# A decoder layer on one core: TensorE's waits in front of the column scores and of the pairs of row scores

## The chip, the cores and the metric

One Trainium2 chip, of which the kernel uses one core. The time is what the device takes for one execution, in microseconds (us), as the median over several runs. Durations of single instructions come from one profiled execution. The engines are named TensorE (PE; its weight loads have a row of their own, PEld), VectorE (DVE), ScalarE (ACT), GpSimd (POOL) and SyncE (SP, which issues the DMAs).

## What is computed

The reference is a decoder layer on x of shape 8 x 256 x 128 (8 batches, 256 tokens, width 128) with 16 heads of width 8 in each attention:

```python
x = x + self_attention(layernorm(x), ...)            # rotary q and k, causal, 256 keys
x = x + cross_attention(layernorm(x), ctx, ctx, w)   # 1601 keys, log(w) added to the scores
x = x + mixture(layernorm(x), ...)                   # 8 experts of 256 hidden units, best 2 of 8

scores = einsum('bhqd,bhkd->bhqk', Q, K) / sqrt(8) + log(w + 1e-20)[:, None, None, :]
attn = softmax(scores, axis=-1)
out = einsum('bhqk,bhkd->bhqd', attn, V)
```

## The kernel before, in words

The program has four stages, one after the other: projections and norms for the self attention, the self attention, the cross attention, and the experts. The change touches the TensorE programs of the two attentions. The cross attention takes most of the time and is described here; the self attention is built in the same way with 8 units for each batch.

**Two sets of scores.** The softmax subtracts a row maximum, and both orders of the scores are needed. *Row scores* have 128 queries on the partitions and keys along the free axis; only their maximum over the keys is wanted (`scores_rows`, matmuls at L1245, for the last 65 keys at L1251; `row_max` on VectorE, L1408 and L1411). The maxima are split into three bf16 parts by GpSimd, turned by TensorE (`turn_maxima`, L1259), copied out by VectorE (L1424) and put as extra rows into the query operand by a DMA. *Column scores* have 128 keys on the partitions and 256 queries along the free axis, with the maximum already taken off in the matmul (`scores_columns`, L1298, written to the PSUM tile S). ScalarE exponentiates them from S (L1371) into x_probs, and TensorE multiplies those with the values (`values`, L1274, into the PSUM tile U).

**Units.** Four heads form a group, so there are 4 groups for each batch, 32 in all. The 1601 keys make 13 key tiles (KT = 13), and one key tile of one group is a unit: 52 units for a batch, 416 in all. A group has XA = 26 row score jobs: 24 of 128 x 512 and two of 128 x 260. They come in pairs: the two of a pair read partitions 0 to 50 and 64 to 114 of the operands. In a usual unit `cross_ring` gives two row jobs, always such a pair, for the group two ahead. In the first batch the first 13 units have three row jobs, later ones two or three; in the last two groups of the last batch there are none.

**The ring.** Row scores and some other short results go through a ring of three PSUM banks. Use number n has bank n mod 3. TensorE counts `filled` up when a bank is written, VectorE counts `drained` up when it has read it. Use n may be written when `drained >= n - 2`, which says that the use three before has been read. The other users of the ring are: "maxima" (the turned maxima; key tile 9 of a usual group), "sums" (the group's weighted sums turned back, L617; key tile 3; VectorE then runs a reciprocal L645 and a product L647), and, once for a batch, "turn" (key tile 5, L628; VectorE L656) and "output" (key tile 7, L637; VectorE L666).

**The order on TensorE,** in unit u: the column scores of u; the row jobs of u; the values of u - 1; then the other ring jobs of u. Each engine runs its instructions in the order of its program. Before the change these waits stand there:

- `scores_columns` waits for `exped >= u - 1` (counted over all units): ScalarE has read unit u - 2 out of the half of S that is now written. Before it, TensorE has already run `values` of u - 2, which waits for the same value of the same semaphore. The only exception is the tail, the last two groups of the last batch: there the column scores of u + 1 come before the values of u - 1.
- Each row job waits for `drained >= use - 2` for its own bank.

In the self attention the column scores (L878) have the same wait, again after `values` of u - 2, in all 64 units but the first two.

Of the kernel before, what the change touches and what calls it, by code (L numbers as in the profile page):

```python
# [43 lines left out]
G = 4  # L44
# [673 lines left out]
def self_attention_stage(nc, io, scr, ring, S4, U, x, v_all, bo, stacks, operands, mask, next_stacks,  # L718
                         ident, identb, context, queries):
    with ExitStack() as ctx:  # L720
# [24 lines left out]
        def base(b, first):  # L745

            return SA + 1 + CH if first else (b - 1) * SRING + SA + 1 + SRING - 3
# [4 lines left out]
        with nc.Block() as block:  # L752
# [65 lines left out]
            def _(pe):  # L818
# [46 lines left out]
                def batch(b, s, half, first, last):  # L865
                    n0, rb = b * SU, (SA + 1 + CH if first else SA + 1 + SRING - 3)
                    use, k = base(b, first), 0
                    for u in range(SU):
                        g, kt = u // 2, u % 2
                        if u == 0:  # L870
                            pe.wait_ge(load_in[s], (half + 1) * 16 * NL)
                            pe.wait_ge(m_in[s], (half + 1) * 32)
                        if not (first and u < 2):
                            pe.wait_ge(exped, n0 + u - 1)
                        w = T - kt * P
                        rows = slice(0, 2 * (PROWS + MP))
                        for j in range(2):
                            pe.matmul(S[:, u % 2, j, 0:2 * w],  # L878
                                      kb[s][rows, 2 * g + j, kt * P:(kt + 1) * P],
                                      qb[s][rows, :, 2 * g + j, kt * P:T],  # L880
                                      start=True, stop=False, skip_group_check=True)
                            mm = pe.matmul(  # L882
                                S[:, u % 2, j, 0:2 * w].rearrange("p (c q) -> p c q", c=2)[:, :, 0:P],
                                identb[:], mask[:, 1, 0:2, :], start=False, stop=True,
                                skip_group_check=True)
                        mm.then_inc(scored, 1)
                        if u == 0 and not first:
                            values(n0 - 1, SU - 1, 1 - s, None)
                        for kind, a in self_ring(u, first, last):
                            r = (rb + k) % 3  # L890
                            if kind == "scores":
                                if a == 0:
                                    pe.wait_ge(load_in[1 - s], (half + (1 + s)) * 16 * NL)
                                scores_rows(use + k, r, 1 - s, a, True)
                            elif kind == "maxima":
                                turn_maxima(use + k, r, (b + 2) * 4)
                            elif kind == "context keys":
                                context.tensor_keys(pe, filled, drained, use + k, ring[r], s, half, a)
                            elif kind == "context values":
                                context.tensor_values(pe, filled, drained, use + k, ring[r], s, a)  # L900
                            elif kind == "sums":
                                beside = None
                                if u == 1:
                                    last_sums = use + k
                                side = query_step(b, u)
                                if side is not None and side[0] == "turn":
                                    q_turned = use + k

                                    def beside(bank):
                                        return queries.tensor_turn(pe, bank, side[1], ident)  # L910
                                elif side is not None:
                                    def beside(bank):
                                        return queries.tensor_project(pe, drained, q_turned, bank)
                                tensor_sums(pe, filled, evac, drained, use + k, ring[r], ub[a % 2],
                                            b * G + a + 1 - (G if u == 1 else 0), ident, beside)
                            elif kind == "turn":
                                turned = use + k
                                tensor_turn(pe, filled, drained, use + k, last_sums, a, ring[r], y, ident)
                            else:
                                tensor_output(pe, filled, drained, use + k, turned, a, ring[r],  # L920
                                              yT, wo)
                            k += 1
                        if u == 1:
                            pe.wait_ge(values_in[s], (half + 1) * 16)
                        if u > 0:
                            values(n0 + u - 1, u - 1, s, None if first and u == 1 else b * G + (u - 1) // 2)
# [6 lines left out]
                n = AFTER + 1  # L933
# [166 lines left out]
XA = 2 * 2 * TT * RC + 2  # L1100
# [50 lines left out]
def cross_attention_stage(nc, io, scr, ring, S4, U, x, stacks, ident, identb, context, queries,  # L1151
                          next_norm, experts):
    with ExitStack() as ctx:
# [33 lines left out]
        def start_bank(first):  # L1187
            return PRO if first else PRO + U0
# [3 lines left out]
        with nc.Block() as block:  # L1192
# [44 lines left out]
            def _(pe):  # L1237
                def scores_rows(use, r, g, a, wait):

                    j, qt, c, par = cross_banks()[a]  # L1240
                    if wait:
                        pe.wait_ge(drained, use - 2)
                    rows = slice(HALF * par, HALF * par + KROWS)
                    if c < RC:
                        pe.matmul(ring[r][:], qb[g][rows, j, qt * P:(qt + 1) * P],  # L1245
                                  kb[g][rows, j, RW * c:RW * (c + 1)], start=True, stop=True)\
                          .then_inc(filled, 1)
                        return
                    for n in range(2 * TT):
                        j, qt = divmod(n, TT)  # L1250
                        mm = pe.matmul(ring[r][:, RT * n:RT * (n + 1)], qb[g][rows, j, qt * P:(qt + 1) * P],  # L1251
                                       kb[g][rows, j, RW * RC:S2], start=(n == 0), stop=(n == 2 * TT - 1),
                                       skip_group_check=True)
                    mm.then_inc(filled, 1)
# [23 lines left out]

                pe.wait_ge(load_in[0], 16 * NL)
                for a in range(XA):  # L1280
                    scores_rows(a, a % 3, 0, a, a >= 3)
                turn_maxima(XA, XA % 3, 1)
                pe.wait_ge(load_in[1], 16 * NL)
                for a in cross_early():
                    scores_rows(XA + 1 + a, (XA + 1 + a) % 3, 1, a, True)

                def scores_columns(b, u, first):

                    g, kt = divmod(u, KT)
                    if kt == 0:  # L1290
                        pe.wait_ge(m_in[g], (b + 1) * 32)
                    if not (first and u < 2):
                        pe.wait_ge(exped, b * UNITS + u - 1)
                    m = P if kt < KT - 1 else LAST
                    for j in range(2):
                        for par in range(2):
                            rows = slice(HALF * par, HALF * par + KROWS + MP)
                            mm = pe.matmul(S[0:m, u % 2, par, j * T:(j + 1) * T],  # L1298
                                           kb[g][rows, j, kt * P:kt * P + m], qb[g][rows, j, :],
                                           start=True, stop=True)  # L1300
                    mm.then_inc(scored, 1)

                def batch(b, first, last):
                    use, k = base(b, first), 0
                    for g in range(G):
                        for kt in range(KT):
                            u = g * KT + kt
# [1 line left out]
                            if not tail or u == (G - 2) * KT:  # L1309
                                scores_columns(b, u, first)  # L1310
                            jobs = cross_ring(g, kt, first, last)
                            for kind, a in jobs:
                                if kind != "scores":
                                    break
                                a, ahead = a
                                if a == 0:
                                    pe.wait_ge(load_in[(g + ahead) % G],
                                               (b + 1 + (g + ahead) // G) * (16 * NL))
                                scores_rows(use + k, (start_bank(first) + k) % 3, (g + ahead) % G, a, True)
                                k += 1  # L1320
                            if tail and u + 1 < UNITS:
                                scores_columns(b, u + 1, first)
                            if u > 0:
                                pg, pk = divmod(u - 1, KT)
                                values(b * UNITS + u - 1, pg, pk, None if first and pg == 0 else b * G + pg, b)
# [26 lines left out]
                n = AFTER + 1  # L1352
# [501 lines left out]
```

## Time and profile before

| | us |
|---|---|
| median of 3 runs | 1005.9 |
| lowest and highest run | 1002.69 and 1009.15 |
| the profiled execution's own time | 1003.86 |
| span of its instructions | 1002.1 |

The granted TensorE clock was 0.959 of full speed over the span. The span is the time from the first to the last instruction; the execution's own time is 1.8 us longer. Busy time counts from an instruction's start to its end as recorded; records of neighbouring instructions may overlap. The row of a matmul or a weight load names what TensorE waited for ahead of it.

### The profile page before, as it was taken

To read this page: it belongs to the slowest core of one execution; us is meant where nothing else is said; L and a number is where in the kernel's file an instruction comes from. 1 tells how busy PE (TensorE), PEld (TensorE's weight loads), DVE (VectorE), ACT (ScalarE), POOL (GpSimd) and SP (SyncE) were. 2 spreads that over 40 slices of the span, in tenths; PEclk is the share of its full clock that TensorE was granted. 3 is DMA by queue.
4 is the path that set the end of the run, shared out by engine and by line. 5 is a ranking of instruction groups with operands and counts; after the bars stand their busy time and mean duration, and the time that the engine had idled before them with its cause. 6 is when DMAs were issued, how large, how long until landed. Compare 5 with 4: busy or idle time off the path is not lost. (4 is left out here: it accounts for less than half of the span.)

```text
span 1002.1 us, 22455 instructions
## 1 busy us (share of the span) xinstructions
PE 911.4 (91%) x8720; PEld 452.7 (45%) x8728; DVE 805.9 (80%) x1740; ACT 585.3 (58%) x681; POOL 190.6 (19%) x289
## 2 busy tenths in 40 slices
PE   1848999999389999999999999999999997999998
PEld 1424555555113333333333333333333325888887
DVE  7964878786399999999999999999999924755554
ACT  2414444445006777878878878788788795422221
POOL 8546344455500000000000000000000003200000
PEclk9979999999659999999999999999999996999999
DMA  5371877778832323242323232323233100000000
GB/s 164 126 201 31 240 239 260 251 244 262 246 123 84 59 49 74 48 76 48 75 48 75 58 65 58 65 59 65 57 65 66 18 3 1 1 12 1 10 10 10
DMA packets 60282, 91.37 MB, mean 91 GB/s; under 512 B 8865, under 2 KB 45217, under 8 KB 59801
## 3 DMA queue, kind: packets, MB, share of 16 engines
q1 hardware_dynamic: 60184, 90.04, 34.9%
q8 instruction: 66, 1.08, 0.5%
q14 instruction: 32, 0.25, 0.1%
HBM read 50.46 MB, written 37.98 MB: 88 GB/s over the span
## 5 line engine op out<-in xcount | busy, mean ns | idle before, releaser
L1371 ACT ACTIVATE x_probs<-S 128x1024 f32<-128x1024 f32 (+1 forms) x416 | 423.7, 1026 | 146.8 <-PE S L1298 135.6
L1408 DVE TENSOR_REDUCE x_pmax<-ring 128x1 f32<-128x512 f32 x768 | 476.3, 682 | 24.5 <-PE ring L1245 23.3
L1274 PE MATMUL U<-x_probs,x_v 128*9 128x256 f32 (+1 forms) x3328 | 258.4, 382 | 2.6 <-ACT x_u L1362 0.4
L1245 PE MATMUL ring<-x_k,x_q 51*128 51x512 bf16 x768 | 204.7, 394 | 18.5 <-PEq L752 9.6
L1298 PE MATMUL S<-x_q,x_k 54*128 54x256 bf16 (+1 forms) x1664 | 164.9, 276 | 0.6 <-ACT x_probs L1371 0.4
L1298 PEld LDWEIGHTS S<-x_q,x_k 54*128 54x128 bf16 (+1 forms) x1664 | 49.0, 96 | 159.8 <-issue 114.5
L1245 PEld LDWEIGHTS ring<-x_k,x_q 51*128 51x128 bf16 x768 | 63.9, 94 | 86.4 <-DVE x_pmax L1408 55.0
L1385 POOL TENSOR_TENSOR x_mparts<-x_nmax,x_zero 128x8 bf16<-128x8 f32 x32 | 6.4, 200 | 504.3 <-DVE x_nmax L1418 504.3
L956 ACT ACTIVATE s_probs<-S 128x1024 f32<-128x1024 f32 x64 | 51.7, 811 | 83.4 <-PE S L882 82.3
L1630 ACT ACTIVATE e_silu<-S 128x512 f32<-128x512 f32 x64 | 38.3, 599 | 100.6 <-PE S L1565 100.6
L1274 PEld LDWEIGHTS U<-x_probs,x_v 128*9 128x9 f32 (+1 forms) x3328 | 50.3, 88 | 101.5 <-issue 75.3
L1026 DVE TENSOR_REDUCE s_nmax<-ring 128x2 f32<-128x512 f32 (+1 forms) x96 | 59.7, 684 | 12.2 <-PE ring L832 8.2
L1678 DVE TENSOR_TENSOR e_hid<-S,e_silu 128x512 f32<-128x512 f32 x64 | 44.1, 691 | 24.6 <-PE S L1565 21.8
L1587 PEld LDWEIGHTS ring<-e_wd,e_hid 128*128 128x128 f32 x512 | 61.9, 191 | 2.4
L1587 PE MATMUL ring<-e_wd,e_hid 128*128 128x128 f32 x512 | 62.1, 275 | 0.0
L1565 PE MATMUL S<-e_x_part,e_wg_part 128*128 (+1 forms) x192 | 58.0, 411 | 1.3 <-DVE e_hid L1678 1.3
L1724 DVE SCALAR_TENSOR_TENSOR e_res<-ring,e_r_cw,e_res 128x128 f32 (+1 forms) x112 | 31.8, 345 | 32.6 <-PE ring L1587 32.3
L1565 PE MATMUL S<-e_x_part,e_wu_part 128*128 (+1 forms) x192 | 54.6, 393 | 0.0
L1565 PEld LDWEIGHTS S<-e_x_part,e_wu_part 128*128 128x128 f32 x192 | 36.5, 190 | 8.0
L1565 PEld LDWEIGHTS S<-e_x_part,e_wg_part 128*128 128x128 f32 x192 | 34.4, 193 | 7.3 <-DVE e_hid L1678 1.9
L186 POOL TENSOR_TENSOR c_rest<-c_keys,c_k 128x1601 f32<-128x1601 f32 x8 | 25.8, 3222 | 51.5 <-ACT c_k L176 51.5
L164 DVE TENSOR_TENSOR c_v<-ring,c_bv 128x128 f32<-128x128 f32 (+1 forms) x128 | 25.0, 257 | 11.7 <-PE ring L146 11.6
(179 smaller groups left out, 954.1 us busy)
## 6 DMA issues: line engine op xcount, KB each, us to landing
scr_ks<-c_k SPq DMA_DIRECT2D x48, 400.2 KB, 7.4
x_k<-scr_ks SPq DMA_DIRECT2D x64, 300.2 KB
scr_v<-c_v SPq DMA_DIRECT2D x8, 936.0 KB, 9.3
x_v<-scr_v SPq DMA_DIRECT2D x32, 234.0 KB, 4.8
c_ctx<-in_ctxT SPq DMA_DIRECT2D x8, 800.5 KB, 6.1
e_wd<-scr_ks_self SPq DMA_DIRECT2D x8, 384.0 KB, 4.6
scr_qs<-xn SPq DMA_DIRECT2D x48, 64.0 KB, 4.1
x_q<-scr_qs SPq DMA_DIRECT2D x64, 48.0 KB
```

The source lines that it names most:

```text
L956: act.activation(probs[:, u % 4, :, 0:w], S[:, u % 2, :, 0:w], ACT.Exp)\
L1026: dve.tensor_reduce(out, ring[r][:].rearrange("p (n k) -> p n k", n=cnt), AX.X, ALU.max, negate=True).then_inc(drained, 1)
L1245: pe.matmul(ring[r][:], qb[g][rows, j, qt * P:(qt + 1) * P], kb[g][rows, j, RW * c:RW * (c + 1)], start=True, stop=True)\
L1274: mm = pe.matmul(U[32 * t:32 * t + VW, 0:T], vv[g][0:m, kt, t, :], probs[0:m, (g * KT + kt) % 4, par, j * T:(j + 1) * T], start=(kt == 0), ...
L1298: mm = pe.matmul(S[0:m, u % 2, par, j * T:(j + 1) * T], kb[g][rows, j, kt * P:kt * P + m], qb[g][rows, j, :], start=True, stop=True)
L1371: act.activation(probs[0:m, u % 4, :, :], S[0:m, u % 2, :, :], ACT.Exp)\
L1408: dve.tensor_reduce(pmax[i][:, par, TT * j + qt, c:c + 1], ring[r][:], AX.X, ALU.max).then_inc(drained, 1)
L1565: mm = pe.matmul(out, stationary(i), moving(j), start=(n == 0), stop=(n == len(PAIRS) - 1))
L1587: mm = pe.matmul(yb[e % 2][:, t * D:(t + 1) * D], hid[(FT * e + f) % 4][:, t * P:(t + 1) * P], wd[:, e, f, :], start=(f == 0), stop=(f == ...
L1630: act.activation(act_out[k % 2][:], gate[k % 2], ACT.Silu).then_inc(silued, 1)
L1678: dve.tensor_tensor(hid[k % 4][:], upb[k % 2], act_out[k % 2][:], ALU.mult)\
L1724: dve.scalar_tensor_tensor(out=res[:, one, :].rearrange("p t d -> p (t d)"), in0=yb[e % 2][:, t * D:(t + 1) * D], scalar=r["cw"][:, one, e ...
```

## The change

It edits waits in TensorE's program alone; no instruction that computes is added or taken out, and no order is changed.

- In both attentions the wait for `exped` ahead of the column scores is left out. In the tail of the cross attention it stays (`ahead=True`).
- In the cross attention, the first row job of a pair waits for `drained >= use - 1`, which is what the second one needed, and the second one no longer waits. Where a unit has three row jobs, the first waits for itself and the second, the second doesn't wait, and the third waits for its own bank. The prologue, which has no values between the row jobs, keeps a wait for each job.

```diff
@@ self attention, pe batch @@
-                        if not (first and u < 2):
-                            pe.wait_ge(exped, n0 + u - 1)
@@ cross attention @@
                 def scores_rows(use, r, g, a, wait):
-                    if wait:
-                        pe.wait_ge(drained, use - 2)
+                    if wait is not None:
+                        pe.wait_ge(drained, wait - 2)
...
-                def scores_columns(b, u, first):
+                def scores_columns(b, u, first, ahead=False):
...
-                    if not (first and u < 2):
+                    if ahead:
                         pe.wait_ge(exped, b * UNITS + u - 1)
...
-                            for kind, a in jobs:
-                                if kind != "scores":
-                                    break
+                            rows = sum(kind == "scores" for kind, a in jobs)
+                            for n, (kind, a) in enumerate(jobs[:rows]):
...
-                                scores_rows(use + k, (start_bank(first) + k) % 3, (g + ahead) % G, a, True)
+                                wait = None if n % 2 else use + k + int(n + 1 < rows)
+                                scores_rows(use + k, (start_bank(first) + k) % 3, (g + ahead) % G, a, wait)
                                 k += 1
                             if tail and u + 1 < UNITS:
-                                scores_columns(b, u + 1, first)
+                                scores_columns(b, u + 1, first, True)
```

## Rows read from the trace of the kernel before

**Rows 1.** The page: busy tenths of two engines in 40 slices of the span

```profile
PE   1848999999389999999999999999999997999998
...
DVE  7964878786399999999999999999999924755554
```

**Rows 2.** Busy time by windows: stretch, length, busy us (count), clock, DMA share, GB/s

```profile
320.00:834.00 514.00, 502.19 (x5931) 177.87 (x5931) 474.94 (x931) 418.01 (x438) 24.08 (x120) 1.00 0.29 56
```

**Rows 3.** Groups by line on DVE: count, busy us, mean ns, idle before

```profile
L1408 DVE TENSOR_REDUCE x_pmax<-ring 128x1 f32<-128x512 f32 x768 | 476.3, 682 | 24.5 <-PE ring L1245 23.3
...
L645 DVE RECIPROCAL x_rec<-ring 128x8 f32<-128x8 f32 x32 | 6.5, 202 | 22.5 <-PE ring L617 22.5
L1424 DVE COPY x_mrows<-ring 24x128 bf16<-24x128 bf16 x32 | 6.4, 199 | 3.0 <-PE ring L1259 3.0
```

**Rows 4.** Timeline around one maxima job: start, us in all, engine, line, count, idle before

```profile
518.14 1.88 DVE L1408 TENSOR_REDUCE x_pmax<-ring 128x1 f32<-128x512 f32 x3
...
518.60 0.62 PE L1274 MATMUL U<-x_probs,x_v 128*9 128x256 f32 x8
...
519.03 0.22 PE L1259 MATMUL ring<-identb,x_mparts 128*24 128x128 bf16 x1
...
519.48 0.39 PE L1245 MATMUL ring<-x_k,x_q 51*128 51x512 bf16 x1
...
519.93 0.20 DVE L1424 COPY x_mrows<-ring 24x128 bf16<-24x128 bf16 x1
520.06 1.26 DVE L1408 TENSOR_REDUCE x_pmax<-ring 128x1 f32<-128x512 f32 x2
...
520.07 0.39 PE L1245 MATMUL ring<-x_k,x_q 51*128 51x512 bf16 x1 [0.21 <-DVE x_pmax L1408]
...
520.39 0.62 PE L1274 MATMUL U<-x_probs,x_v 128*9 128x256 f32 x8
...
520.94 0.39 PE L1298 MATMUL S<-x_q,x_k 54*128 54x256 bf16 x4
521.06 0.10 PEld L1245 LDWEIGHTS ring<-x_k,x_q 51*128 51x128 bf16 x2
521.17 0.38 PE L1245 MATMUL ring<-x_k,x_q 51*128 51x512 bf16 x2
...
521.59 1.29 DVE L1408 TENSOR_REDUCE x_pmax<-ring 128x1 f32<-128x512 f32 x2 [0.26 <-PE ring L1245]
...
522.27 0.35 PE L1251 MATMUL ring<-x_k,x_q 51*128 51x65 bf16 x8
...
522.79 0.75 DVE L1411 TENSOR_REDUCE x_pmax<-ring 128x4 f32<-128x260 f32 x2
...
523.75 0.69 DVE L1408 TENSOR_REDUCE x_pmax<-ring 128x1 f32<-128x512 f32 x1 [0.21 <-PE ring L1245]
```

**Rows 5.** Timeline around one sums job, one group later

```profile
528.45 0.72 PE L1245 MATMUL ring<-x_k,x_q 51*128 51x512 bf16 x2
...
528.77 0.09 PEld L1245 LDWEIGHTS ring<-x_k,x_q 51*128 51x128 bf16 x1 [0.34 <-DVE x_pmax L1408]
528.87 0.22 DVE L647 TENSOR_TENSOR x_y<-ring,x_rec 128x64 f32<-128x64 f32 x1
529.01 3.17 DVE L1408 TENSOR_REDUCE x_pmax<-ring 128x1 f32<-128x512 f32 x5
...
529.88 0.38 PE L1245 MATMUL ring<-x_k,x_q 51*128 51x512 bf16 x2
```

**Rows 6.** Timeline of DVE behind one turn job

```profile
514.47 2.61 DVE L1408 TENSOR_REDUCE x_pmax<-ring 128x1 f32<-128x512 f32 x4
```

**Rows 7.** Timeline of PE: the row pair behind the same turn job

```profile
513.98 0.69 PE L1245 MATMUL ring<-x_k,x_q 51*128 51x512 bf16 x2
```

**Rows 8.** Self attention, timeline of PE: matmuls ahead of column scores

```profile
213.60 1.61 PE L138 MATMUL ring<-c_ctx,c_wk 128*128 128x401 f32 x4
```

**Rows 9.** The same stretch on PEld: the column scores' weight load

```profile
214.72 0.10 PEld L878 LDWEIGHTS S<-e_wg,e_wd 102*128 102x128 bf16 x1
```

More of the change, by code:

```diff
@@ L1280, in _ @@
                 for a in range(XA):
-                    scores_rows(a, a % 3, 0, a, a >= 3)
+                    scores_rows(a, a % 3, 0, a, a if a >= 3 else None)
                 turn_maxima(XA, XA % 3, 1)
@@ L1284, in _ @@
                 for a in cross_early():
-                    scores_rows(XA + 1 + a, (XA + 1 + a) % 3, 1, a, True)
-                def scores_columns(b, u, first):
+                    scores_rows(XA + 1 + a, (XA + 1 + a) % 3, 1, a, XA + 1 + a)
+                def scores_columns(b, u, first, ahead=False):
                     g, kt = divmod(u, KT)
```

## The prediction, made before the changed kernel ran

> **What bounds the kernel now.** I read the page's slices first [rows 1]. From slice 14 to slice 33 both TensorE and VectorE show a 9: that is the cross attention, half of the time. The windows confirm it: from 320 to 834 us TensorE is busy for 502 of 514 us and VectorE for 475, ScalarE for 418, at full clock, with DMA engines at 0.29 [rows 2]. Which of the first two sets the pace can't be read from shares. The groups by line give VectorE's work: 768 row reductions, each recorded with 682 ns, with 24.5 us of idle time before them, nearly all released by row matmuls [rows 3]. The timeline shows how they follow each other: three take 1.88 us together, so starts are (1.88 - 0.68) / 2 = 0.60 us apart [rows 4]. A usual unit has two, 1.20 us. TensorE alone needs less: in the stretch behind a maxima job, where VectorE is not ahead, the row pairs start at 521.17 and 522.27, 1.10 us apart [rows 4]. So VectorE sets the pace in most units, and TensorE stands in a ring wait; only after a short ring job does VectorE wait for TensorE (0.33 us at 521.59: the reduction ahead began at 520.06 + 0.60 and had its 0.60 us until 521.26).
>
> **The removed wait for exped costs nothing.** TensorE has passed the same wait in the values of u - 2, so it never holds. What could cost is its presence: a load with a wait might not be fetched ahead. In the self attention the load for the column scores, which carries this wait, starts at 214.72, while four matmuls that end at 213.60 + 1.61 = 215.21 are still running [rows 8, 9]. In the cross attention the loads of a row pair, with a ring wait that is already met, start 0.12 us after the column scores' first matmul, inside their 0.39 us [rows 4]. A met wait doesn't hold a load back. I take 0 for the 64 - 2 units of the self attention and for the cross attention; the bound from below is rival 1.
>
> **The ring wait: two constants.** (a) A freed bank: the reduction at 518.14 + 0.60 = 518.74 frees the bank of the row matmul at 519.48, that at 519.34 the one at 520.07. So a waiting row matmul starts 0.74 us after the start of the reduction that frees its bank. (b) A late row: where VectorE waits, its reduction starts 521.59 - 521.17 = 0.42 us after the matmul [rows 4].
>
> **The second row matmul of a pair** starts when it did, and all behind it on TensorE (values, column scores, for ScalarE too) hangs on the second one. The two read different partitions and run side by side (two in 0.38 us where neither waits, one alone 0.39 [rows 4]), so a pair that starts together at the second one's time ends with it. TensorE gains nothing and loses nothing. What the edit does move is the first one: it becomes as late as the second.
>
> **In a usual unit that is free, narrowly.** The bank of the second is freed by the reduction that is two ahead of the first one's own. A loop over both constants is 0.74 + 0.42 = 1.16 us, and VectorE needs the row after 2 x 0.60 = 1.20. The margin is 0.04 us. I take 0, and the other side is rival 3.
>
> **Behind a short job it is not free.** There the job between has taken the time of a reduction away. For the maxima job [rows 4]: before, the first row matmul runs at 519.48, VectorE copies the maxima at 519.93 and goes on with its row at 520.06. After, both row matmuls start at 520.07, and VectorE starts at 520.07 + 0.42 = 520.49: 0.43 us late. Then it goes on from there: second row 521.09, free at 521.69. TensorE comes to the next pair at 521.17 as before, but the pair now waits for the reduction of 520.49: 520.49 + 0.74 = 521.23. Rows ready 521.65, VectorE starts them at 521.69, when it is free, 0.10 us later than the 521.59 of before: of the 0.43, the idle 0.33 is given back. The small pair (before from 522.27) needs the bank of that reduction: 521.69 + 0.74 = 522.43. Before, its second half stood there until 521.59 + 0.74 = 522.33 and the first half ran ahead; so TensorE is now 0.10 us late as well, and the VectorE start of 523.75, which waited for TensorE, comes 0.10 later. Behind it VectorE is saturated and carries the 0.10 on. Loss: 0.10 us, bounds 0 (all absorbed) and 0.43 (nothing given back).
>
> For the sums job [rows 5]: the second row matmul starts at 528.77, the first ran 0.33 earlier (0.72 - 0.39). VectorE's product is at 528.87, its row at 529.01. After, the row starts at 528.77 + 0.42 = 529.19, 0.18 late, and the second row ends its 0.60 at 530.39. The next pair, 529.88 before, waits for 529.19 + 0.74 = 529.93, so VectorE is the later one: 530.39, where it was 529.88 + 0.42 = 530.30 before. Loss 0.09, bounds 0 and 0.18.
>
> For a turn job [rows 6, 7]: the second row matmul is 0.69 - 0.39 = 0.30 behind the first, so at 514.28, and the row at 514.70 where it was 514.47: 0.23 late. Of the 2.61 us of the four reductions behind it, 3 x 0.60 + 0.68 = 2.48 is work, so 0.13 of idle time gives some of it back. Loss 0.10, bounds 0 and 0.23. For an output job the two matmuls of the pair stand 0.03 us apart in the trace: 0.03, bounds 0 and 0.03.
>
> **The sum.** There are 32 maxima copies and 32 reciprocals in the trace [rows 3]. One maxima job is in the prologue and one has no row jobs behind it: 30. Of the sums, one is at the end and two are in the tail: 29. Turn and output: one for each batch from the second on, 7 each. 30 x 0.10 + 29 x 0.09 + 7 x 0.10 + 7 x 0.03 = 3.0 + 2.6 + 0.7 + 0.2 = 6.5 us. Nothing hides it, as the stage ends when its last reduction and unit are done. The profiled execution took 1003.86 us, so by its own time 1010.4; the median of the runs, 1005.9, is 2.0 above it, which would give 1012.4. I take 1011.5, between the two. A change under 1% (10 us) is about what a measurement of this kernel can't tell from none.
>
> **Rival 1: faster, 8%.** Column scores follow values with a gap: values at 520.39, column scores at 520.94, 0.55 us, while the maxima job, which stands in the same place, starts 519.03 - 518.60 = 0.43 us after the values [rows 4]. If the wait for exped were the cause of these 0.12 us, TensorE would gain them wherever it sets the pace: three units behind a maxima job (0.33 us and more of idle VectorE to win back) and one behind a sums job, say 0.4 us x 30 = 12 us, and 62 x 0.12 = 7 us in the self attention at most. With the 6.5 lost, 1004 - 12 - 7 / 2 + 6.5 = 995. Against it stands that the maxima load has waits too, and [rows 8, 9]. The Trainium skill speaks for it (TensorE: Matmul & The Clock Gate, on the reorder window): TensorE may pull weight loads ahead of running matmuls; freed of its wait, this load could be one. It speaks against it too (TensorEngine Tiling (Array Packing), Key Properties): "Changing tiling mode (not just tile) drains the TensorE", and values and column scores cut the array differently, while the turned maxima have 24 columns and fit in the values' cut. By that rule the gap stays, and the time is my sum.
>
> **Rival 2: no difference, 20%.** The idle 0.33 and later 0.29 us behind a maxima job take the whole delay, because the freed bank comes a little sooner than 0.74, and the sums job likewise: 1004 to 1006 us. My 0.10 is a difference of times known to 0.02, so this is near.
>
> **Rival 3: clearly slower, 17%.** Two ways. If nothing is given back, 30 x 0.43 + 29 x 0.18 + 7 x 0.23 = 19.7 us, about 1024. Or the margin of 0.04 us is not there, because two loads that start cold together bring the first row later than one alone: it decides once the loop of 1.16 grows past 1.20. With 0.10 more, the length of a load at 521.06, some 260 saturated pairs (384 pairs, 9 of 13 units saturated) lose 0.06 each, 16 us, on top of 6.5: about 1026.
>
> **How the numbers follow.** My forecast, a loss of 3 to 10 us, has 55%; it lies within 1%, as does rival 2. Rival 1 is faster by 1% for nearly all of its 8%, rival 3 slower by 1%, and of my own case some 3% passes 10 us. That gives 0.08, 0.72 and 0.20. The range runs from 1003 (rival 2 with a low run) to 1020 (half way into rival 3).
>
> **What would show it.** Right: no row pair in usual units with more than a few hundredths of a us between its matmuls; behind each maxima job the row reduction starts 0.5 us or so after the copy, not 0.13; the pair behind it no longer finds VectorE idle for 0.33; the gap of 0.55 from values to column scores stays; a group (13 units) is 0.2 us longer; the self attention is unchanged. Wrong: a values to column scores distance near 0.43; VectorE idle in usual units between reductions, where it was saturated; or a group as long as before.

## The result, and the profile after

The changed kernel takes 1013.75 us (median of 13 runs, 1010.86 to 1016.15) where the kernel before takes 1006.13 us (1002.69 to 1009.15): a ratio of 1.0076, 95% interval 1.0059 to 1.0093. It is 7.6 us slower. The profiled execution has a span of 1011.8 us, 9.7 more than before.

Line numbers behind L873 have moved by two: the row jobs' matmuls are L1243 now (L1245 before), the row reductions L1406 (L1408), the maxima copy L1422 (L1424), the column scores L1296 (L1298).

First where the time went. Busy time by windows of the changed kernel, the stages cut at the first and the last reduction of the cross attention (columns as in [rows 2]: stretch, length, busy of PE, PEld, DVE, ACT, POOL, clock, DMA share, GB/s):

```profile
0.00:275.70 275.70, 209.97 (x1619) 122.86 (x1627) 193.72 (x499) 104.32 (x139) 148.26 (x141) 0.93 0.69 206
275.70:844.10 568.40, 535.79 (x6159) 160.49 (x6157) 517.37 (x1005) 430.52 (x450) 25.71 (x128) 0.97 0.29 59
844.10:1011.80 167.70, 158.17 (x944) 140.89 (x944) 94.95 (x237) 50.46 (x92) 16.73 (x20) 0.94 0.02 7
```

and the same stages of the kernel before:

```profile
0.00:275.20 275.20, 211.22 (x1619) 124.02 (x1627) 193.85 (x499) 104.31 (x139) 148.30 (x141) 0.93 0.69 206
275.20:834.80 559.60, 542.73 (x6159) 188.54 (x6157) 516.77 (x1005) 430.59 (x450) 25.70 (x128) 0.97 0.29 60
834.80:1002.10 167.30, 157.45 (x944) 140.16 (x944) 95.27 (x237) 50.41 (x92) 16.61 (x20) 0.95 0.02 7
```

The cross attention is 8.8 us longer, the stages around it 0.5 and 0.4. VectorE's busy time in it is the same within 0.6 us, so the added time is idle time. TensorE's busy time is 6.9 us lower, as the two matmuls of a pair now run side by side, so its idle time grows by more than the stage. The groups by line say whose (columns as in [rows 3]); this is VectorE's row reduction and TensorE's weight load for the row jobs in the changed kernel:

```profile
L1406 DVE TENSOR_REDUCE x_pmax<-ring 128x1 f32<-128x512 f32 x768 | 471.6, 682 | 33.0 <-PE ring L1243 28.9
...
L1243 PEld LDWEIGHTS ring<-x_k,x_q 51*128 51x128 bf16 x768 | 40.1, 93 | 126.6 <-DVE x_pmax L1406 110.4 <-issue 10.7 <-DVE x_mrows L1422 0.3
```

VectorE's idle time before row reductions grew from 24.5 us [rows 3] to 33.0. The load's idle time behind VectorE is large because the first load of each pair now stands in the wait as well; what counts is what VectorE gets late.

The timeline of the changed kernel around the same maxima job as in [rows 4]:

```profile
524.69 0.20 DVE L1422 COPY x_mrows<-ring 24x128 bf16<-24x128 bf16 x1
524.82 0.10 PEld L1243 LDWEIGHTS ring<-x_k,x_q 51*128 51x128 bf16 x2 [0.77 <-DVE x_pmax L1406]
524.83 0.39 PE L1243 MATMUL ring<-x_k,x_q 51*128 51x512 bf16 x2 [0.49 <-DVE x_pmax L1406]
...
525.15 0.62 PE L1272 MATMUL U<-x_probs,x_v 128*9 128x256 f32 x8
525.25 2.48 DVE L1406 TENSOR_REDUCE x_pmax<-ring 128x1 f32<-128x512 f32 x4 [0.36 <-PE ring L1243]
...
525.70 0.39 PE L1296 MATMUL S<-x_q,x_k 54*128 54x256 bf16 x4
526.00 0.10 PEld L1243 LDWEIGHTS ring<-x_k,x_q 51*128 51x128 bf16 x2 [0.18 <-DVE x_pmax L1406]
526.00 0.39 PE L1243 MATMUL ring<-x_k,x_q 51*128 51x512 bf16 x2
...
527.20 0.31 PE L1249 MATMUL ring<-x_k,x_q 51*128 51x65 bf16 x8
...
528.63 0.69 DVE L1406 TENSOR_REDUCE x_pmax<-ring 128x1 f32<-128x512 f32 x1 [0.22 <-PE ring L1243]
```

Both matmuls of the pair now start together, at 524.83, and side by side take the 0.39 us of one. The reduction behind the copy starts 0.56 us after the copy, where it was 0.13 [rows 4]: 0.43 late. The four reductions behind it take 2.48 us, that is 3 x 0.60 + 0.68, without a gap: the 0.33 us of idle time that stood there before is gone. From copy to the next starved reduction it is 528.63 - 524.69 = 3.94 us, before 523.75 - 519.93 = 3.82: a loss of 0.12.

The sums job, in the changed kernel, against [rows 5]:

```profile
533.66 0.39 PE L1243 MATMUL ring<-x_k,x_q 51*128 51x512 bf16 x2 [0.17 <-DVE x_pmax L1406]
533.75 0.22 DVE L647 TENSOR_TENSOR x_y<-ring,x_rec 128x64 f32<-128x64 f32 x1
...
534.08 1.89 DVE L1406 TENSOR_REDUCE x_pmax<-ring 128x1 f32<-128x512 f32 x3
```

From the product to the first reduction 0.33 us, before 0.14: 0.19 late. The three reductions behind it have no gap (1.89 = 2 x 0.60 + 0.68, within 0.01), where five took 3.17 before with 0.09 of idle time in them: a loss of about 0.10.

### The profile page after: what moved, and what is told of

It is laid out like the page before. It is cut to its first block and busy times, and to the rows that moved or that the text cites. A ratio compares the mean times of both kernels' runs of the same rounds, so it can differ in the third digit from the quotient of the medians.

```text
span 1011.8 us, 22424 instructions
## 1 busy us (share of the span) xinstructions
PE 903.9 (89%) x8720; PEld 424.2 (42%) x8728; DVE 806.0 (80%) x1740; ACT 585.3 (58%) x681; POOL 190.7 (19%) x289
## 5 line engine op out<-in xcount | busy, mean ns | idle before, releaser
L1406 DVE TENSOR_REDUCE x_pmax<-ring 128x1 f32<-128x512 f32 x768 | 471.6, 682 | 33.0 <-PE ring L1243 28.9
L1243 PE MATMUL ring<-x_k,x_q 51*128 51x512 bf16 x768 | 165.4, 398 | 35.1 <-DVE x_pmax L1406 24.9
L1296 PE MATMUL S<-x_q,x_k 54*128 54x256 bf16 (+1 forms) x1664 | 165.2, 276 | 0.6 <-ACT x_probs L1369 0.6
L1296 PEld LDWEIGHTS S<-x_q,x_k 54*128 54x128 bf16 (+1 forms) x1664 | 49.0, 96 | 159.9 <-issue 149.2
L1243 PEld LDWEIGHTS ring<-x_k,x_q 51*128 51x128 bf16 x768 | 40.1, 93 | 126.6 <-DVE x_pmax L1406 110.4
L880 PE MATMUL S<-mask,identb 128*128 128x256 bf16 x128 | 34.4, 281 | 0.0
```

Source lines behind the costliest of these rows:

```text
L880: mm = pe.matmul(S[:, u % 2, j, 0:2 * w].rearrange("p (c q) -> p c q", c=2)[:, :, 0:P], identb[:], mask[:, 1, 0:2, :], start=False, stop=True,
L1243: pe.matmul(ring[r][:], qb[g][rows, j, qt * P:(qt + 1) * P], kb[g][rows, j, RW * c:RW * (c + 1)], start=True, stop=True)\
L1296: mm = pe.matmul(S[0:m, u % 2, par, j * T:(j + 1) * T], kb[g][rows, j, kt * P:kt * P + m], qb[g][rows, j, :], start=True, stop=True)
L1406: dve.tensor_reduce(pmax[i][:, par, TT * j + qt, c:c + 1], ring[r][:], AX.X, ALU.max).then_inc(drained, 1)
```

## The experiments

The times below are those of each kernel beside runs of the kernel before on the same chip. Beside them stands a finer measure, which leaves the other stages out: the distance from the first to the last column scores' matmul of the cross attention, as the trace of each kernel gives it for that line. For the kernel before and the changed one:

```profile
L1298 PE MATMUL S<-x_q,x_k x1664: 269/279/418, 295.9 to 829.3; 54*128 54x256 bf16 x171, 54*65 54x256 bf16 x14
```

```profile
L1296 PE MATMUL S<-x_q,x_k x1664: 269/279/418, 296.4 to 838.5; 54*128 54x256 bf16 x171, 54*65 54x256 bf16 x14
```

(x1664 is the count, then shortest, median and longest in ns, then first and last start.) That is 533.4 us before and 542.1 after, 8.7 more.

| kernel | ratio to before, 95% interval | distance, us | against before |
|---|---|---|---|
| changed | 1.0076 (1.0059 to 1.0093) | 542.1 | +8.7 |
| only the exped waits out | 0.9993 (0.9983 to 1.0004) | 533.6 | +0.2 |
| only the pair wait | 1.0079 (1.0061 to 1.0096) | 542.1 | +8.7 |
| pair wait, but not behind short jobs | 1.0005 (0.9995 to 1.0015) | 534.5 | +1.1 |
| pair wait only behind short jobs | 1.0100 (1.0085 to 1.0116) | 541.6 | +8.2 |
| pair wait in the first batch alone | one run, 1005.94 us | 535.4 | +2.0 |
| extra met wait, each column scores | 1.0004 (0.9992 to 1.0016) | 533.8 | +0.4 |
| changed, extra met wait at each pair | 1.0100 (1.0085 to 1.0115) | 545.7 | +12.3 |
| first row job waits for all banks | one run, 1226.98 us | 753.8 | +220.4 |
| second row job behind the values, after maxima | 0.9946 (0.9933 to 0.9960) | 527.1 | -6.3 |
| the same after maxima, sums, turn | 0.9953 (0.9940 to 0.9967) | 527.2 | -6.2 |
| first of these two, short jobs apart | 0.9965 (0.9952 to 0.9979) | 529.8 | -3.6 |

**The two edits apart.** Only the waits for exped are taken out; the row jobs keep their own waits:

```diff
-                                wait = None if n % 2 else use + k + int(n + 1 < rows)
+                                wait = use + k
```

> Only the waits for exped in front of the column scores are left out, in both attentions; every row job waits for its own bank as before. Theory (a met wait costs nothing): the profile of before, group by group within 0.02 us, 16.35 us for a usual group of the cross attention, values to column scores still 0.55 us, and a time within 0.3% of before. Rival (the wait held the weight load back): values to column scores 0.43 us, a group shorter by 0.2 us or more, 6 to 15 us faster in all.

Measured: no difference. The timeline still has 0.56 us from the values to the column scores (519.82 to 520.38), with no wait for exped left:

```profile
518.47 0.22 PE L1257 MATMUL ring<-identb,x_mparts 128*24 128x128 bf16 x1
...
519.82 0.62 PE L1272 MATMUL U<-x_probs,x_v 128*9 128x256 f32 x8
520.38 0.39 PE L1296 MATMUL S<-x_q,x_k 54*128 54x256 bf16 x4
```

Rival 1 of the prediction falls with this. The other half is the changed kernel with the waits for exped put back:

```diff
+                        if not (first and u < 2):
+                            pe.wait_ge(exped, n0 + u - 1)
...
-                    if ahead:
+                    if not (first and u < 2):
                         pe.wait_ge(exped, b * UNITS + u - 1)
```

> Only the pair wait is made; the waits for exped stay. Theory: all of the loss is here, so the same as the changed kernel: a usual group 0.21 to 0.23 us longer than before, the first group of a later batch 0.38 longer, the cross attention 8 to 9 us longer, 7 to 8 us in all. Rival (both edits matter, the exped edit giving something back): slower than the changed kernel by 2 us or more.

Measured: the changed kernel's loss, all of it.

**Where the pair wait costs.** In the unit that follows a ring job other than row scores, each row job waits for its own bank again; everywhere else the pair wait stands:

```diff
+                            behind_short = kt > 0 and any(
+                                kind != "scores" for kind, a in cross_ring(g, kt - 1, first, last))
...
+                                if behind_short:
+                                    wait = use + k
```

> The changed kernel, but in a unit behind a maxima, sums, turn or output job the first row job waits for its own bank and the second for none of its own... that is, where the unit has two row jobs the second is then covered only if its bank is free, so see the code: the first waits as before and the second has no wait.

That text describes the code wrongly and gives no number, so it tests nothing by itself: behind a short job both row jobs wait, each for its own bank, as in the kernel before. Measured: the loss is gone, +1.1 us of distance, all but 0.3 of it in the first group. There this execution stood longer at the lower of TensorE's two clock levels than the kernel before did, whose granted clock in the same window is 1.00 (more on this under the first batch):

```profile
303.50:308.00 4.50, 4.50 (x32) 0.91 (x30) 3.40 (x6) 2.05 (x2) 0.00 (x0) 0.50 0.59 244
```

So at full clock the units that are not behind a short job, the great majority, pay nothing for the pair wait. The counterpart has the pair wait only behind short jobs:

```diff
+                                wait = use + k
+                                if behind_short:
+                                    wait = None if n % 2 else use + k + int(n + 1 < rows)
```

> The counterpart of the kernel before last but three: the pair wait only in the units behind a maxima, sums, turn or output job (66 pairs of 384), every other row job waits for its own bank. Theory (the loss is made behind short jobs): a usual group 0.22 us longer than before, the first group of a batch 0.38, as in the changed kernel; batch 0 only 0.8 us or so longer in all, as its stretch at the lower clock is spared; 7 to 8 us slower than before. Rival (the narrow margin of the saturated units costs as well): under 4 us slower.

Measured: +8.2 us of distance, and a ratio of 1.0100, 9.4 us. The two together settle where the loss is made: in 73 units of 416. ("The kernel before last but three" is the one just above.) One part of the expectation missed: batch 0 is 1.6 us longer, not 0.8. So most of what batch 0 loses is lost behind short jobs too, and not to the clock.

**The first batch.** Here the changed kernel lost more than its share. The pair wait in batch 0 alone:

```diff
-                                wait = None if n % 2 else use + k + int(n + 1 < rows)
+                                wait = (None if n % 2 else use + k + int(n + 1 < rows)) if first else use + k
```

> The changed kernel with the pair wait in the first batch alone; all later batches wait for each bank. Theory: batch 0 of the cross attention 1.9 us longer than before, of which 0.4 is lost while the granted clock is at its lower level, since the loop of both constants is then longer than two reductions; no difference in any later group. Rival (that 1.9 is the chance of one execution): within 0.5 us of before in batch 0.

Measured: +2.0 us of distance, 1.9 of it in batch 0: from the first column scores of batch 0 to those of batch 1 it is 372.78 - 295.89 = 76.89 us before, 78.76 here, and 375.19 - 296.40 = 78.79 in the changed kernel. By groups the changed kernel loses 0.89, 0.15, 0.21 and 0.65 us there. The first and the last of these are dear, for three reasons.

The first is the clock. TensorE starts the stage at the lower of its two clock levels (1.2 GHz, a granted clock of 0.50); the windows of the changed kernel show it from 260 us, the end of the self attention, to about 304 us:

```profile
260.00:304.00 44.00, 27.02 (x84) 5.86 (x86) 27.26 (x51) 3.07 (x3) 6.02 (x14) 0.50 0.61 201
304.00:310.00 6.00, 5.29 (x62) 1.78 (x58) 5.51 (x11) 3.31 (x4) 0.00 (x0) 0.96 0.11 41
```

In the first units of the cross attention a row matmul, recorded with 0.38 us at full clock, takes 0.60:

```profile
L1243 PE MATMUL ring<-x_k,x_q x11: 602/606/631, 295.7 to 302.4; 51*128 51x512 bf16 x11
```

The loop of a freed bank is then, by estimate, 1.16 + 0.22 = 1.38 us, longer than two reductions. By the first maxima copy, which stands 318.12 - 275.21 = 42.91 us behind the stage's first reduction before and 319.06 - 275.72 = 43.34 in the changed kernel, 0.43 us are lost. Only part of that is the pair wait's: the second unit takes 3.49 us instead of 3.30, 0.19 more, in each of the kernels that have the pair wait there, and 3.30 in those that don't. The rest goes with the moment at which the clock rises. The windows give it: in the kernel before 303.26 us, 28.05 behind the first reduction; in the changed kernel 304.42, 28.70 behind it; and in a kernel without any pair wait, the one with an extra met wait ahead of the column scores (below), 304.52, 28.90 behind its first reduction at 275.62. Of these, the windows of before, changed and extra met wait, and the copy of the last one:

```profile
303.00:304.00 1.00, 0.96 (x11) 0.30 (x7) 0.95 (x3) 0.32 (x1) 0.00 (x0) 0.87 1.00 401
304.00:305.00 1.00, 1.00 (x15) 0.41 (x15) 0.73 (x2) 0.40 (x1) 0.00 (x0) 0.79 0.62 238
304.00:305.00 1.00, 1.00 (x11) 0.22 (x9) 0.54 (x2) 0.69 (x1) 0.00 (x0) 0.74 0.45 172
318.94 0.20 DVE L1425 COPY x_mrows<-ring 24x128 bf16<-24x128 bf16 x1
```

That kernel too has its copy 318.94 - 275.62 = 43.32 us behind the first reduction, with no pair wait at all. So about half of the 0.43 came with a later rise of the clock, which happens without the pair wait too. Whether the pair wait also delays the rise is not shown: in three kernels with it (changed, only the pair wait, first batch alone) the clock rises 28.6 to 28.7 us behind the first reduction.

The second reason: in the first 13 units there are three row jobs in each, so VectorE is never starved behind the maxima job and has nothing to give back:

```profile
319.06 0.20 DVE L1422 COPY x_mrows<-ring 24x128 bf16<-24x128 bf16 x1
319.62 2.48 DVE L1406 TENSOR_REDUCE x_pmax<-ring 128x1 f32<-128x512 f32 x4 [0.36 <-PE ring L1243]
```

This maxima job of the changed kernel costs its full 0.43 us.

The third is in the last group of batch 0, where `cross_ring` puts the maxima job at key tile 4, directly behind the sums job at key tile 3. Before and after:

```profile
362.76 0.20 DVE L1424 COPY x_mrows<-ring 24x128 bf16<-24x128 bf16 x1
362.89 3.67 DVE L1408 TENSOR_REDUCE x_pmax<-ring 128x1 f32<-128x512 f32 x6
```

```profile
364.73 0.20 DVE L1422 COPY x_mrows<-ring 24x128 bf16<-24x128 bf16 x1
365.29 3.08 DVE L1406 TENSOR_REDUCE x_pmax<-ring 128x1 f32<-128x512 f32 x5 [0.36 <-PE ring L1243]
```

Before, six reductions follow the copy without a gap (5 x 0.60 + 0.68 = 3.68), so here too nothing is given back: 0.56 us behind the copy instead of 0.13, 0.43 lost. With the 0.19 of the sums job just ahead that is 0.62 of the 0.65 us of this group.

**The constants of the ring.** The kernel before, where the first row job of a pair waits until nothing is left in the ring:

```diff
+                                both = a % 2 == 0 and len([1 for q in jobs if q[0] == "scores"]) == 2
+                                if both:
+                                    pe.wait_ge(drained, use + k)
```

> The kernel before, but where a unit has two row jobs the first waits until all three banks have been read, one more than in the changed kernel. Theory (0.74 us from the start of the freeing reduction to the row matmul, 0.42 from there to the next reduction, 0.60 for a reduction): a usual unit takes 0.74 + 0.42 + 0.60 = 1.76 us instead of 1.20, so some 0.56 x 12 = 6.5 us more for a group, 170 to 210 us slower in all. Rival (the constants overlap in part): under 0.4 us for each unit, under 140 us.

Measured (one run): 222 us more than the runs of before beside it. The timeline has a unit of 1.77 us, where 1.76 was forecast:

```profile
599.05 0.68 DVE L1411 TENSOR_REDUCE x_pmax<-ring 128x1 f32<-128x512 f32 x1
600.21 1.29 DVE L1411 TENSOR_REDUCE x_pmax<-ring 128x1 f32<-128x512 f32 x2 [0.48 <-PE ring L1245]
601.98 1.29 DVE L1411 TENSOR_REDUCE x_pmax<-ring 128x1 f32<-128x512 f32 x2 [0.48 <-PE ring L1245]
```

The reduction at 599.05 frees the ring, the next starts 1.16 us later, which is 0.74 + 0.42. A usual group at full clock takes 23.07 us, 6.7 more than the 16.35 of before and about 13 times 1.77, so the two constants hold over hundreds of units. (The expectation has a slip: 0.56 x 12 is 6.7, not 6.5.) The total lies above the expected range, and the excess is in batch 0, which alone is 48 us longer: between 327 and 430 us the clock is at its lower level in three stretches of 24 us, and a unit there takes about 3.3 us. One of them, and the time behind them:

```profile
327.20:351.00 23.80, 19.29 (x121) 4.66 (x121) 11.41 (x21) 7.93 (x8) 0.80 (x4) 0.50 0.22 42
430.00:830.00 400.00, 293.66 (x3319) 84.82 (x3311) 293.72 (x536) 233.93 (x241) 13.63 (x68) 1.00 0.23 44
```

From 430 us on TensorE stands idle in every unit just as well and keeps the full clock, so its idle time alone doesn't explain the falls in batch 0. Their cause is open.

**Does a met wait cost?** One more wait in front of each column scores of the cross attention, on a semaphore that was met long before:

```diff
                         pe.wait_ge(exped, b * UNITS + u - 1)
+                        pe.wait_ge(w_in, 16)
```

> The kernel before with one more wait in front of the column scores of each unit of the cross attention, on a semaphore met long before. Theory (a met wait is taken while the values' matmuls run and costs nothing): the time and the groups of before within 0.02 us for each group. Rival (waits cost time on TensorE's path): 0.05 us in each unit that TensorE paces, 4 of 13, so 0.2 us for each group, 6 us in all.

Measured: no difference in the ratio; of the 0.4 us of distance all is in the first group, where the clock rose later (above). The same extra wait at the first row job of each pair, in the changed kernel, was meant to use up the 0.04 us of margin:

```diff
                         pe.wait_ge(drained, wait - 2)
+                        if met:
+                            pe.wait_ge(w_in, 16)
```

> The changed kernel with a second wait, on a semaphore that was met long before, behind the ring wait of each first row job, so that a freed bank is taken a little later. Theory (the saturated units have a margin of 0.03 us in the changed kernel): the row matmul then comes 0.05 to 0.1 us later, the margin is used up, and each saturated unit (about 9 of 13) grows by 0.02 to 0.07 us: 0.2 to 0.6 us more for a group than the changed kernel, 6 to 20 us in all. Rival (there is more slack than that): the time of the changed kernel.

Measured: 1014.47 us, ratio 1.0100, close to the changed kernel. It doesn't test the margin, and the trace shows why: the extra wait became an instruction of its own ahead of the load (665 semaphore instructions on TensorE against 286 in the changed kernel), and the ring wait stayed on the load, so the freed bank was taken no later. The margin itself was not tried by lengthening the loop at full clock. The 3.6 us of distance over the changed kernel come in the first two groups (2.51 and 2.24 us longer than before, where the changed kernel has 0.89 and 0.15), where the clock differs; from the third group on the two kernels agree within 0.01 us a group. There is a second stretch at the lower level,

```profile
303.00:308.00 5.00, 5.00 (x38) 1.03 (x30) 4.05 (x7) 2.05 (x2) 0.00 (x0) 0.50 0.23 97
308.60:322.20 13.60, 11.36 (x117) 3.39 (x113) 12.84 (x25) 8.10 (x8) 0.80 (x4) 1.00 0.01 2
322.20:329.00 6.80, 6.80 (x57) 1.88 (x56) 4.66 (x9) 3.44 (x5) 0.00 (x0) 0.50 0.35 85
```

(windows of this kernel), and the first one lasted past 308 us. Why the clock fell again in this execution is open.

**A version that beats both.** If the dear thing is that TensorE stands between the two row jobs behind a short job, it can do something else there. In the kernel before, in the unit behind a maxima job, the second row job goes behind the values:

```diff
+                            rows = [a for kind, a in jobs if kind == "scores"]
+                            late = len(rows) == 2 and kt > 0 and any(
+                                kind == "maxima" for kind, a in cross_ring(g, kt - 1, first, last))
+                            for n, (a, ahead) in enumerate(rows):
+                                if late and n == 1:
+                                    break
...
+                            if late:
+                                a, ahead = rows[1]
+                                scores_rows(use + k, (start_bank(first) + k) % 3, (g + ahead) % G, a, True)
+                                k += 1
```

> The kernel before, but in the unit behind a maxima job TensorE runs the first row job, then the values, then the second row job. The 0.6 us in which it stood between the two are then used for the values. Theory (a short ring job costs what TensorE stands in front of the second bank): behind each maxima job the next pair comes at least 0.2 us earlier, VectorE's idle 0.33 falls under 0.1 and the 0.29 two units later to about 0.17; a usual group 0.35 us shorter, some 30 groups, 8 to 11 us faster than before. Rival (the two extra changes between values and scores cost TensorE what it gains): within 2 us of before.

Measured: 998.93 us, ratio 0.9946, 5.8 us faster than before: less than the 8 to 11 expected. Its timeline:

```profile
500.07 0.39 PE L1245 MATMUL ring<-x_k,x_q 51*128 51x512 bf16 x1
...
500.39 0.62 PE L1274 MATMUL U<-x_probs,x_v 128*9 128x256 f32 x8
500.53 0.20 DVE L1430 COPY x_mrows<-ring 24x128 bf16<-24x128 bf16 x1
500.66 1.99 DVE L1414 TENSOR_REDUCE x_pmax<-ring 128x1 f32<-128x512 f32 x3
...
500.94 0.39 PE L1245 MATMUL ring<-x_k,x_q 51*128 51x512 bf16 x1
500.94 0.50 PE L1298 MATMUL S<-x_q,x_k 54*128 54x256 bf16 x3
...
501.17 0.38 PE L1245 MATMUL ring<-x_k,x_q 51*128 51x512 bf16 x1
```

The next pair begins at 501.17, 1.10 us after the first row job of this one, not 1.69 as in [rows 4] (519.48 to 521.17), and VectorE's idle 0.33 shrinks to 0.11 (three reductions in 1.99 us instead of 1.88). That is, nearly, the first half of the expectation, which had it under 0.1. The second half, 0.29 of idle time two units later falling to 0.17, didn't come: a usual group is 0.22 us shorter, not 0.35. The row job takes the place of the gap, too: values to row job is 0.55 us, and the column scores follow it with no gap. The Trainium skill (TensorEngine Tiling (Array Packing), Key Properties) says that changing the tiling mode drains the engine; the trace agrees, since the 0.12 us go with the change from the values to either kind of scores, whatever wait stands there. Nor is it the data type: the fp32 transposes of the sums jobs, which use all 128 columns, start 0.55 us behind the values in all 31 places of the kernel before (394.33 and 394.88 in one of them), the turned maxima with their 24 columns 0.43 or 0.44 in all but one of 30.

With the same reordering behind sums and turn jobs:

```diff
-                                kind == "maxima" for kind, a in cross_ring(g, kt - 1, first, last))
+                                kind in ("maxima", "sums", "turn")
+                                for kind, a in cross_ring(g, kt - 1, first, last))
```

> As the last one, but the second row job stands behind the values after a sums and a turn job too. Theory: those jobs cost VectorE only 0.09 and 0.13 us of idle time, and the second row comes 0.1 us later than before, so within 0.05 us of the last kernel for each group, in all within 2 us of it. Rival (TensorE's standing is what costs, wherever it is): another 0.1 us for each group, 3 us or more faster than the last one.

Measured: no further gain, as expected. And with the two short row jobs in different units:

```diff
+    return banks[:-1] + [(None, None, RC, par) for par in (1, 0)] + banks[-1:]
```

> The kernel with the second row job behind the values after a maxima job, and the two short row jobs (128 x 260) no longer in one unit: key tile 11 has a long and a short one, key tile 12 a short and a long one. Theory (in the unit with both short ones VectorE has 0.67 us of work for 1.10 us of TensorE and then idles 0.29): the idle time falls to 0.15 to 0.2, a group is 0.1 us shorter, 2 to 4 us faster than without this, 995 to 997 where before is 1005. Rival (the idle time only moves): the time of that kernel, 0.994 of before.

Measured: a miss, 0.9965, 2.7 us of distance more than without it (the intervals of the two ratios overlap slightly). Its trace shows both short reductions still in a row (0.76 us for two), and the idle time behind them larger than before, 506.90 - (505.91 + 0.60) = 0.39 us:

```profile
505.24 0.76 DVE L1417 TENSOR_REDUCE x_pmax<-ring 128x4 f32<-128x260 f32 x2
505.91 0.68 DVE L1414 TENSOR_REDUCE x_pmax<-ring 128x1 f32<-128x512 f32 x1
506.90 0.69 DVE L1414 TENSOR_REDUCE x_pmax<-ring 128x1 f32<-128x512 f32 x1 [0.30 <-PE ring L1245]
```

The idle time only moved, and grew.

## Why the prediction came out, step by step

- **VectorE sets the pace, except behind short jobs.** Held. With the pair wait kept out of those units the time is that of before; with it only there, 8.2 of the 8.7 us are lost. One reading was loose: in slice 33 of [rows 1] VectorE shows a 2, not a 9, as the last two groups have no row jobs, and the stage begins at 275 us, at the end of slice 11. Nothing in the sum hangs on it.
- **The wait for exped costs nothing.** Held, shown by taking it away (0.9993) and by adding another (1.0004). In the self attention the stage before 275 us is within 0.5 us.
- **TensorE neither gains nor loses by the pair wait.** Held at full clock: the pair starts together and takes the time of one.
- **The constants 0.74 and 0.42.** Held: 1.16 in the kernel that waits for all banks. In the saturated units of the changed kernel nothing is lost at full clock. How much further the loop could grow was not shown.
- **The maxima job.** Forecast 0.43 late, 0.33 given back, 0.10 lost; read 0.43 and 0.12 lost. The sums job: forecast 0.18 late and 0.09 lost, read 0.19 and about 0.10. A usual group is 0.22 us longer, the sum of the two. Turn and output were not read one by one; the first group of a batch, which has both, is 0.15 us longer still, where 0.13 was forecast.
- **The sum, 6.5 us.** Too low: 8.7 in the distance, 7.6 in the medians. The term that was mis-sized is batch 0, where each job stands at the price of a usual group. Its seven jobs were down for 0.67 us and the batch lost 1.9. Of the 1.2 between them, two maxima jobs with nothing to give back, one in the first and one in the last group, make 0.33 each, the sums job of the last group 0.1, and what is lost by the first copy 0.4, half of it with a later rise of the clock. The giving back had been worked out for two row jobs in a unit and several units between sums and maxima; neither holds everywhere in batch 0. The 66 jobs of the later batches lost 6.8 where 5.8 was forecast: 0.01 to 0.02 us for each, as 0.12 and 0.10 for 0.10 and 0.09.
- **The time, 1011.5 us.** Measured 1013.75. Of the 2.2 us between them, half is the sum (7.6 for 6.5, in the medians) and half the base: 1011.5 stands on 1005.0, and the median of before over 13 runs is 1006.13.
- **Rival 2** (all absorbed) is out. **Rival 3** happened in the small: by its first way, nothing given back, in two maxima jobs of batch 0, and by its second, a loop longer than two reductions, for 0.19 us while the clock is at its lower level.

## What to carry to other kernels

A ring of buffers between two engines has a loop time: from the start of the consumer's job that frees a buffer to the start of its job on the refilled one. Compare it with what the consumer has queued in between; here it was 1.16 us against 1.20, free, but behind a job of 0.13 us instead of 0.60 the same wait cost 0.1 us even after 0.33 of a delay of 0.43 had been given back, and the full 0.43 where there was no idle time to give. Merging two waits into the stricter one saves nothing where a met wait is free, and makes the first job as late as the second; where an engine stands between two jobs, its other work can go there: behind the maxima jobs this gained 5.8 us here, behind the sums and turn jobs nothing more.

## What was not expected

- A wait that was already met was free on TensorE even where it became an instruction of its own: one more wait for each of 414 units, which made 383 more semaphore instructions in the trace, changed the distance by 0.4 us of 533, and that in the first group, where the clock rises.
- Idle time that looks wasted was a store: 0.33 us of VectorE's idle time behind each maxima job took up three quarters of a delay of 0.43.
- The end of the first stretch at the lower clock moves from execution to execution, from about 303 to past 308 us, and the first group of the stage with it: by 0.4 us in a kernel without the pair wait, which is twice what the pair wait costs a usual group. Comparing profiles by their first units needs a look at the clock first.
